# An audio tower on one core: the last group's pooling weights on VectorE, attention two slots forward

## The diff under test

The function that makes the pooling weights is taken out of the GpSimd program and given the engine as an argument. GpSimd makes the weights of quads 0 to 12 as before; VectorE makes those of quads 13 to 15, all three in slot 70 (before: GpSimd in slots 70, 71 and 72). The last group's poolings, statistics, whitening and what follows come two slots earlier, and OFFSET goes from 82 to 80, so all of attention and of the experts comes two slots earlier against the token stage.

```diff
-    normed = {g: full[g + 1] + 1 if g < LAST else full[g] + 13 for g in full}
+    normed = {g: full[g + 1] + 1 if g < LAST else full[g] + 11 for g in full}
...
-    at_pool = {full[g] + 7 + k if g < LAST else full[g] + 9 + k: i for i, (g, k) in home.items()}
+    at_pool = {full[g] + 7 + k: i for i, (g, k) in home.items()}
...
-                slot = full[g] + 5 if g < LAST else full[g] + 5 + i - a
+                slot = full[g] + 5
...
+    def pooling_weights(eng):
+        def weights(i, n):
+            g, k = home[i]
+            items = slice(4 * i, 4 * i + 4)
+            if n == 0:
+                eng.wait_ge(S["cs"], g + 1)
+                if i >= 1:
+                    eng.wait_ge(S["wm"], i)
+                eng.tensor_tensor(part[:], cs[:, :, items].unsqueeze(3).to_broadcast([128, 2, 4, TN]),
+                                 K["iota"].unsqueeze(1).unsqueeze(1).to_broadcast([128, 2, 4, TN]),
+                                 ALU.subtract).then_inc(S["part"], 1)
+            elif n == 1:
+                eng.wait_ge(S["part"], 3 * i + 1)
+                eng.tensor_scalar(part[:, :, :, 0:TN - 1], part[:, :, :, 0:TN - 1], 0.0, 1.0, ALU.max, ALU.min
+                                 ).then_inc(S["part"], 1)
+            elif n == 2:
+                eng.tensor_scalar(part[:, :, :, TN - 1:TN], part[:, :, :, TN - 1:TN], 0.0, None, ALU.max
+                                 ).then_inc(S["part"], 1)
+            else:
+                eng.wait_ge(S["part"], 3 * i + 3)
+                if i >= 3:
+                    eng.wait_ge(S["pool"], i - 2)
+                eng.tensor_tensor(wm[:, i % 3, :, :], part[:, 1, :, :], part[:, 0, :, :], ALU.subtract
+                                 ).then_inc(S["wm"], 1)
+        return weights
...
     def vector(ve):
...
+        weights = pooling_weights(ve)
...
             if s in at_cum:
                 keep_sums(at_cum[s])
+            if s == full[LAST] + 5:
+                for piece in pieces[s]:
+                    weights(*piece)
             if s in at_white:
                 whiten(at_white[s])
...
     def gpsimd(po):
+        weights = pooling_weights(po)
         def slot(s):
             for i, n in pieces.get(s, ()):
-                weights(i, n)
+                if home[i][0] < LAST:
+                    weights(i, n)
...
-    OFFSET = 82
+    OFFSET = 80
```

## What the kernel has to compute

```python
z = gelu(f @ mlp_w1 + mlp_b1); z = gelu(z @ mlp_w2 + mlp_b2)
imp = sigmoid((z @ mlp_w3 + mlp_b3)[..., 0]) + TEMP
imp = imp / sum(imp, axis=1) * (T / 2)
cs = cumsum(imp, axis=1)
p = maximum(cs[:, :, None] - arange(Tn)[None, None, :], 0.0)
d = pc[:, :, :-1] - pc[:, :, 1:]                  # pc: p with one zero column behind
wmat = d - pad(d, ((0, 0), (1, 0), (0, 0)))[:, :-1, :]
pooled = einsum('btn,btc->bnc', wmat, f)
h = relu(cnorm(pooled))                           # whitened over channels
h = h + attention(layernorm(h))                   # 16 heads, one K/V head
h = h + experts(layernorm(h))                     # 8 experts, top 2
```

## Where the time went without the edit

| | |
|---|---|
| median of 3 runs | 1906.72 us (1905.3 to 1909.61) |
| span of the profiled execution | 1904.0 us |
| busy share PE, DVE, ACT, POOL | 93%, 80%, 71%, 48% |
| pooling weights of quads 13 to 15 on POOL | first op starts 1005.69 us, last one ends 1019.55 us |
| first and second projection of queries on PE | 1011.33 us, 1016.30 us |
| scores of attention's slot 0 start on PE | 1034.43 us |
| granted PE clock 990 to 1000, 1005 to 1030, 1060 to 1150 us | 1.00, 0.50, 1.00 |

### One profiled run, no edit

One profiled execution on the slowest core, in us unless ns is written; L12 is line 12 of the kernel. 1 busy time (PEld: TensorE's weight loads), 2 busy tenths in 40 slices (PEclk: granted clock), 3 DMA queues, 4 the chain that ended last, 5 costly groups with the idle time before them and its releaser, 6 DMA issues.

```text
span 1904.0 us, 35529 instructions
## 1 busy us (share of the span) xinstructions
PE 1769.8 (93%) x10789; PEld 1273.9 (67%) x10789; DVE 1526.9 (80%) x3377; ACT 1346.5 (71%) x3865; POOL 918.6 (48%) x1544
## 2 busy tenths in 40 slices
PE   3999999999999987999997899999999999989998
PEld 2778888888887765887775666666666666654443
DVE  5788888888888865566756998999999989886665
ACT  1567776776767753443444999999999999986765
POOL 1122232232232210032237999999999999983200
PEclk9999999999999998999996999999999999999999
DMA  3311111111111100000000000000000000004554
GB/s 95 100 40 44 34 38 46 34 36 47 36 34 46 30 1 1 1 1 1 1 1 1 2 2 2 2 2 2 2 2 2 2 2 2 2 13 173 195 214 164
DMA packets 30520, 69.05 MB, mean 36 GB/s; under 512 B 14108, under 2 KB 14748, under 8 KB 28028
## 3 DMA queue, kind: packets, MB, share of 16 engines
q1 hardware_dynamic: 30332, 66.78, 10.8%
HBM read 45.12 MB, written 2.36 MB: 25 GB/s over the span
## 4 chain that ended last, share of the span: by engine, by line
PE 24%; POOL 18%; issue 10%; DVE 7%; ACT 2%; DVEq 0%; POOLq 0%; ACTq 0%
POOL apb L1575 5%; PE ps L65 4%; PE ps L67 3%; PE ps L66 3%; PE ps L1778 3%; POOL atq L1561 3%; POOL aqr L1561 2%; POOL atq L1568 2%; POOL aqr L1568 2%; PE ps L1201 1%; PE ps L1218 1%; PE ps L1764 1%; PE ps L1228 1%; PE ps L1189 1%; DVE apT L1336 1%
## 5 line engine op out<-in xcount | busy, mean ns | idle before, releaser
L1461 ACT ACTIVATE apb<-ps,amx 128x128 f32<-128x128 f32 x1024 | 362.3, 377 | 11.0 <-DVE amx L1321 8.7
L1575 POOL TENSOR_TENSOR apb<-apb,arc 128x512 f32<-128x512 f32 x256 | 265.8, 1043 | 54.9 <-DVE arc L1329 54.6
L1461 ACT ACTIVATION_READ_ACCUMULATOR apb<-ps,amx 128x1 f32 x1024 | 223.5, 218 | 0.0
L1201 PEld LDWEIGHTS ps<-const,apb 128*128 128x128 f32 x1024 | 109.5, 141 | 153.1 <-DVE apT L1336 85.5
L583 POOL TENSOR_TENSOR h0h<-h0h,const 128x1 fp32r<-128x1 f32 x256 | 46.6, 217 | 338.6 <-DVE h0l L479 338.6
L65 PE MATMUL ps<-h0h,w123h 128*128 128x512 f32 x512 | 203.4, 397 | 0.0
L66 PE MATMUL ps<-h0l,w123h 128*128 128x512 f32 x512 | 203.1, 397 | 0.0
L67 PE MATMUL ps<-h0h,w123l 128*128 128x512 f32 x512 | 203.0, 396 | 0.0
L1336 DVE COPY apT<-ps 128x512 f32<-128x512 f32 x256 | 171.5, 670 | 35.4 <-PE ps L1201 34.9
L1201 PE MATMUL ps<-const,apb 128*128 128x128 f32 x1024 | 166.0, 285 | 34.7 <-DVE apT L1336 28.6
L479 DVE SCALAR_TENSOR_TENSOR h0l<-ps,h0h 128x1024 fp32r<-128x1024 f32 x128 | 156.1, 1219 | 46.9 <-ACT h0h L383 46.9
(11 more groups left out here) (325 smaller groups left out, 5035.6 us busy)
## 6 DMA issues: line engine op xcount, KB each, us to landing
h<-gates SPq DMA_DIRECT2D x8, 2048.0 KB, 7.2
atq<-gates SPq DMA_DIRECT2D x8, 2048.0 KB, 7.1
x0k<-x0h SPq DMA_DIRECT2D x128, 72.0 KB
x<-in_x SPq DMA_DIRECT2D x32, 192.0 KB, 2.6
x0k<-x0l SPq DMA_DIRECT2D x64, 72.0 KB
x0k<-x0h SPq DMA_DIRECT2D x64, 48.0 KB
out<-akT SPq DMA_DIRECT2D x16, 128.0 KB, 1.9
x0k<-x0l SPq DMA_DIRECT2D x32, 48.0 KB
```

The costliest lines, as they stand in the source:

```text
L1201: last = pe.transpose(ps[:, TB, h * T:(h + 1) * T], pb[:, i % 2, 4 * k + h, :], K["ident"])
L1461: last = ac.activation(pb[:, i % 2, head, :], ps[:, SB[n % 3], h * T:(h + 1) * T], ACT.Exp, bias=mx[:, k, h:h + 1], accum_out=sm[:, i % 2, ...
L1575: po.tensor_tensor(p, p, rc[:, i % 2, 4 * k:4 * k + 4].unsqueeze(2).to_broadcast([T, 4, T]), ALU.mult).then_inc(S["pn"], 1)
```

## A guess before measuring

Bound: the hand-over's loop of latencies (PE, VectorE, ScalarE), paced by in-order waits. Rope distance 1.4 + 5.5 + 2.0 + 0.7 = 9.6 us against 5.0, less an earlier first rope: likely 3 us later, 1909.5 us, range 1902.5 to 1914.5.

## Timing with the edit

About level: a run takes 0.25% more time than it did.

The changed kernel takes 1911.88 us (median of 11 runs, 1908.23 to 1915.59), the kernel before in the same runs 1907.43 us. The ratio is 1.0025, 95% interval [1.0016, 1.0034]: slower, by about 4.8 us (0.0025 x 1907).

What follows compares the result with a forecast made beforehand.

Steps and rivals of the forecast that it cites:

- GpSimd's 12 us of weights: Hand-over to attention: pooling weights run beside the rope loop, nothing of the last group waits, so the 12 us lie off the path.
- VectorE's block: Slot 70, between first and second rope: three quads of weights at 1.8 us each, 5.5 us added on the path.
- the two statistics: Two statistics of the preceding group on VectorE now also fall between the ropes, 1.0 us each, 2.0 us together.
- the two slots: Attention starts two slots sooner, about 2 us each; doubted to come through; if whole, 4 us shorter, 1902.5 us.
- ScalarE's table load: Before the first rope: ScalarE's wait for layer 3 now stands before the 1.28 us load that was hidden.
- bias terms on PE: Before the first rope: 3.57 us of PE work at line 1711 moves ahead of the totals and sums.
- the order behind the second rope: After the second rope: relative order as before; no size of its own given.
- about 3 us of loss: Second rope at 1018.6 to 1022 us, 1 to 4.5 us later than before, likely 3 us; time 1909.5 us.
- The first rope, put between 1009 and 1012.5 us: VectorE, hand-over: the first rope starts somewhere between 1009 and 1012.5 us, against 1012.57 us before.
- the distance of the ropes: First to second rope on VectorE, start to start: 9.6 us where they took 5.0 us.

## Looking back

### Why the prediction was right

The main cause of the slowdown: VectorE makes the pooling weights of quads 13 to 15 between the first and the second rope of the queries (their rotation by position), in a 6.2 us block (1016.29 to 1022.46 us), and VectorE's sum of squares and second rope stand behind it in program order; ScalarE waits 6.98 us and PE 7.21 us for what follows from them. With this work made by no engine, and everything else as in the changed kernel, the kernel took 1905.23 us, a ratio of 0.9991 to the kernel before, where the changed one has 1.0025. The step between the two, 1.0025 / 0.9991 = 1.0034 or about 6.5 us, is the block. The two traces say the same: both have the first rope 12.56 us after layer 3 of the MLP, and their first scores of attention start 6.46 us apart (33.83 and 40.29 us after it).

Point by point:

- That GpSimd's 12 us of weights were off the path in the kernel before was right. With them made by no engine and all slots as before, the ratio was 0.9996 [0.9987, 1.0006].
- That VectorE's block lies between the two first ropes, and stretches their distance from 5.0 to 9.6 us, was right: it became 10.19 us. Term by term, the first rope with what stands between it and the block was put at 1.4 us and took 1.60, the block at 5.5 and took 6.17, the two statistics behind it at 2.0 and took 1.85, the sum of squares at 0.7 and took 0.57. The block was longer because its first subtraction ran 1.66 us beside a GpSimd operation in place of 0.69.
- That the two slots, 4 us if they came through whole, do not come through whole was right. The running sums of the importances came 3.6 us later after layer 3 (9.83 against 6.21 us), with ScalarE's table load now behind its wait for layer 3 and 3.57 us of bias terms on PE ahead of the totals, so the first rope came 1.1 us sooner and not 4. That size is not fixed: with the same slots and the weights on GpSimd the first rope came 3.1 us sooner, at a mean granted clock of 0.69 in place of 0.54 from layer 3 on. With the two-slot move and no weights of these quads at all, the whole kernel had a ratio of 0.9991 [0.9981, 1.0001].
- That the order behind the second rope is as before, so that its delay is carried on, was right: the second rope came 4.11 us later after layer 3, the first scores 4.76 us, the eighth copy of probabilities 4.81 us, and the measured ratio is worth 4.8 us.
- The size was somewhat low: about 3 us of loss was forecast (1909.5 us) and 4.45 us came by the medians (1911.88 us). Against the 4.81 us of the hand-over three terms were short. The first rope, put between 1009 and 1012.5 us in the time of the trace of before, with the likely loss of 3 us implying 1010.9, fell at 998.90 + 12.56 = 1011.46 us when reckoned from the same layer 3; the distance of the ropes was 0.6 us more than forecast; and 0.7 us came behind the second rope, where nothing was reckoned.
- The prediction looked for the cost of the two-slot move in the hand-over alone. The traces of this schedule are also later inside the MLP, ahead of layer 3, which it put at nothing without saying so (last section).
- Its chances leaned the other way by a little: within 0.2% had 0.43 and slower by over 0.2% had 0.40, and the loss was 0.25%. The range was 12 us wide, so that the time lay inside it says less than the mechanism does.

### What to carry to other kernels

Before moving work to a faster engine, ask whether anything waits for it where it is; a chain of waits that runs through an engine's busy time does not prove it. Then look at what stands behind the new place in that engine's program. With the old slots the same work on VectorE, 5.3 us, stood ahead of the first rope, where VectorE would mostly have waited: that rope came 1.4 us later and the whole kernel showed no loss (ratio 0.9992). Between the first and the second rope, two links of a loop of four engines, it cost about 6.5 us. Two slots taken out of the schedule moved the first rope by 1.1 us of the 4 hoped for and the kernel by nothing clear of noise (0.9991). And work that was free beside the longer schedule (GpSimd's 12 us) can come onto the path in the shorter one: with the weights on GpSimd and the slots two forward the kernel took 1911.28 us, a ratio of 1.0021.

### What the runs showed of the hardware

A VectorE operation with two operands in SBUF was held up beside a GpSimd operation. The 128x512 subtraction takes 0.69 us alone; the one that started at 1016.29 us, 0.17 us behind a 1.27 us GpSimd addition (1016.12 to 1017.39), took 1.66 us, and ended 0.56 us after that addition: about as if it had run behind it. The Trainium skill, "SBUF — State Buffer", section "Who interferes with whom", says that an instruction of VectorE with two SBUF inputs contends with a GpSimd instruction that reads SBUF, and that the order of issue decides which of the two blocks; the trace agrees, by 1.66 against 0.69 us, with the GpSimd addition the first to start.

GpSimd is far slower than VectorE at one step of this work and less so at the others. The clamp of 128x504 took it 1.89 to 1.90 us in quads 13 to 15 beside 0.42 on VectorE, while the subtraction of 128x512 took 1.04 beside 0.69.

In all three traces of kernels two slots forward PE ran part of the stretch from 876 to 880 us at a granted clock of 0.50, which is 1.2 GHz (means of 0.61 to 0.69 over these 4 us); in the three with the old slots it was 1.00 there. In all six PE had stood idle for 2.5 us just before. From the first to the last of VectorE's 64 weighted sums of the MLP the three two slots forward take 258.8 to 258.9 us, the others 255.5 to 256.3. Against the trace with the old slots and no weights, 1.5 to 1.6 us arise at that fall of the clock, in slot 35, ahead of the first operation that either program has in another place, and it is open why.

About 1.8 us more arise a few slots on, and there the change does act: what VectorE prepares once for attention, ten operations in 3.9 us, belongs to attention's slots and comes two slots sooner with them. In the changed kernel it falls ahead of a split of layer 1's result (L59 into w123h) and the first weighted sum behind it stands a further 2 us late.

```profile
897.49 0.21 DVE L1373 CAST maskt<-const 64x128 bf16<-64x128 f32 x1
...
899.98 1.36 DVE L60 TENSOR_TENSOR wl<-wpool,wh 128x1152 fp32r<-128x1152 f32 x1
901.26 0.42 DVE L59 CAST w123h<-z1f 128x512 fp32r<-128x512 f32 x1
```

That this place costs 1.8 us is read from the traces and was not tested by a run of its own. The kernel two slots forward without weights has the same loss in the MLP (258.83 us) and still measured a ratio of 0.9991, and its first scores, 1.70 us sooner after layer 3, make up for about half of it; whether its other executions have the whole of it is open. The changed kernel has it too, so it does not touch the 6.5 us between these two.
